# Reordering the steps of an expert feed-forward, and two more PSUM banks for the retention ahead of it

**Trace summary.** One profiled execution on the slowest core, in us unless ns is written; L12 is line 12 of the kernel. 1 busy time (PEld: TensorE's weight loads), 2 busy tenths in 40 slices (PEclk: granted clock), 3 DMA queues, 4 the chain that ended last, 5 costly groups with the idle time before them and its releaser, 6 DMA issues.

```text
span 870.8 us, 10811 instructions
## 1 busy us (share of the span) xinstructions
PE 651.9 (75%) x3605; PEld 428.6 (49%) x3605; DVE 545.5 (63%) x1219; ACT 373.1 (43%) x882; POOL 199.2 (23%) x199
## 2 busy tenths in 40 slices
PE   2655750069996776777898866989988789999898
PEld 1543320055663333336786752565666355555655
DVE  4577879738887866413437546566663567778643
ACT  4121359431115555423223213455555567767621
POOL 1111610018644534540002001132222201100000
PEclk8675685589998888855555558899999999999999
DMA  9300000000000000000000000000000000000000
GB/s 339 151 0 1 0 0 0 0 0 1 1 1 1 0 0 0 1 0 1 0 0 0 1 0 1 0 2 1 1 1 2 0 2 1 1 2 1 1 13 36
DMA packets 2781, 12.27 MB, mean 14 GB/s; under 512 B 432, under 2 KB 560, under 8 KB 2608
## 3 DMA queue, kind: packets, MB, share of 16 engines
q1 hardware_dynamic: 2736, 11.69, 3.5%
HBM read 10.64 MB, written 1.05 MB: 13 GB/s over the span
## 4 chain that ended last, share of the span: by engine, by line
PE 47%; DVE 20%; issue 20%; POOL 6%; ACT 4%; DMA 1%; SPq 0%; DVEq 0%; POOLq 0%; ACTq 0%
PE bank L1768 4%; PE bank L1499 3%; PE bank L1514 3%; PE bank L719 3%; PE bank L892 2%; POOL area L1035 2%; PE bank L885 2%; PE bank L1859 2%; PE bank L1815 2%; PE bank L1848 2%; PE bank L1830 2%; PE bank L307 2%; PE bank L731 2%; POOL area L1039 2%; PE bank L2137 1%
## 5 line engine op out<-in xcount | busy, mean ns | idle before, releaser
L293 POOL TENSOR_TENSOR rstd<-var,minus_half 128x4 f32<-128x4 f32 x28 | 29.3, 1045 | 352.4 <-DVE var L246 352.4
L1990 ACT ACTIVATE area<-bank,area 128x128 f32<-128x128 f32 x256 | 74.2, 402 | 5.9 <-DVE area L2044 5.9
L2044 DVE TENSOR_REDUCE area<-bank 128x4 f32<-128x512 f32 x64 | 41.1, 684 | 32.2 <-PE bank L2137 32.2
L731 PE MATMUL bank<-area 128*128 128x128 f32 x96 | 14.7, 327 | 54.7 <-DVE area L696 54.7
L307 PE MATMUL bank<-pack,xn 128*128 128x128 f32 x112 | 23.5, 348 | 39.6 <-DVE xn L263 25.3
L1755 POOL TENSOR_TENSOR area<-area 128x512 f32<-128x512 f32 x32 | 32.6, 1041 | 72.4 <-DVE area L1676 72.4
L1602 ACT ACTIVATE area<-bank,area 128x128 f32<-128x128 f32 x128 | 36.3, 376 | 28.8 <-DVE area L1685 28.8
L319 DVE SCALAR_TENSOR_TENSOR x_all<-bank,tg,x_all 128x512 f32<-128x512 f32 (+1 forms) x20 | 15.0, 749 | 47.5 <-PE bank L1217 24.0
L731 PEld LDWEIGHTS bank<-area 128*128 128x128 f32 x96 | 14.3, 241 | 55.7 <-DVE area L696 55.7
L2146 PE MATMUL bank<-pack,area 128*128 128x128 f32 x256 | 37.1, 282 | 5.8 <-ACT area L1998 5.1
L307 PEld LDWEIGHTS bank<-pack,xn 128*128 128x128 f32 x112 | 16.4, 178 | 49.9 <-issue 23.2
(11 more groups left out here) (327 smaller groups left out, 1661.6 us busy)
## 6 DMA issues: line engine op xcount, KB each, us to landing
pack<-in_pack SPq DMA_DIRECT2D x1, 4309.5 KB, 22.7
out<-x_all SPq DMA_DIRECT2D x4, 256.0 KB, 2.3
x_all<-in_x SPq DMA_DIRECT2D x1, 768.0 KB, 7.9
area<-in_cell SPq DMA_DIRECT2D x1, 768.0 KB, 9.3
area<-in_seq SPq DMA_DIRECT2D x1, 768.0 KB, 10.5
ctxT<-in_ctxT SPq DMA_DIRECT2D x1, 768.0 KB, 11.4
ctx<-in_ctx SPq DMA_DIRECT2D x1, 768.0 KB, 12.7
pack<-in_pack SPq DMA_DIRECT2D x1, 576.0 KB, 13.0
```

Of the source, the lines that this page charges most:

```text
L731: last = pe.matmul(by4(1 + k)[:, b, :], q[:, c, b * 128:b * 128 + 128], f_wT[:, 6 + c, :], start=(c == 0), stop=(c == C0 - 1))
L1990: last = act.activation(c_p[:, m % 4, g, :], by4(4 + m % 4)[:, g, :], ACT.Exp, bias=c_nmax[:, m % 4, g:g + 1])
L2044: dve.tensor_reduce(c_nmax[:, m % 4, :], by4(4 + m % 4), AX_X, ALU.max, negate=True).then_inc(l3a_max, 1)
```

**Old kernel.**

| What | Value |
|---|---|
| median of 3 runs | 872.13 us (871.16 to 873.1) |
| profiled execution, its own time | 872.58 us |
| its span | 870.8 us |
| TensorE products busy | 651.9 us (75%) |
| VectorE busy | 545.5 us (63%) |
| ScalarE busy | 373.1 us (43%) |
| GpSimd busy | 199.2 us (23%) |
| chain that ended last | PE 47%, DVE 20%, issue 20%, POOL 6% |

**Task.**

```python
x = x + tanh(g_xattn[1]) * retention(layernorm(x), ctx, ctx)
x = x + tanh(g_ffn[1]) * ffn(layernorm(x))

def ffn(x):
    xc = silu(pointwise(causal_conv3(x)))
    x1 = x + xc
    logits = x1 @ router_w.T + router_b
    top_v, top_i = lax.top_k(logits, 2)
    rw = sum(one_hot(top_i, 8) * softmax(top_v)[..., None], axis=-2)
    ye = silu(einsum('bsd,eod->bseo', x1, expert_w) + expert_b)
    combined = einsum('bse,bseo->bso', rw, ye)
    h = rmsnorm(x1 + combined @ out_w.T + out_b, norm_w)
    return h + gelu(h @ ff_down_w.T + ff_down_b) @ ff_up_w.T + ff_up_b
```

**Patch.** The end of a group in the feed-forward is split. Before, `final` put h (as a product with the identity) and the up-projection into one bank, and one update added it to x. Now TensorE transposes h right behind `down`, VectorE adds it to x (`first_part`), and only then the up-projection goes into the same bank, with an update of its own, behind the third weighting. h is scaled inside the ranking of the logits instead of behind it, and so is the shift of the next norm made there. The turn of x for group i + 2 stands at the end of step i on TensorE, and expert products stand ahead of the transposes `combined`. The constants of the expert bias are made on GpSimd instead of VectorE, and two sums of layer 3's weights move from layer 0 to the end of this layer. In the retention the sums use six banks instead of four, except the last two.

```diff
 l0f_pool:
+            l1f_const_pool(pool, ended)
 l0f_dve:
             rounded(1)
-            l1f_const_dve(dve, ended)
+        def l1a_bank(t):
+            return t % 6 if t < NG * NK - 2 else t % 6 + 2
 l1a_dve by_q:
-                                  bank[2 + (i * NK + n) % 4][:, :]...
+                                  bank[l1a_bank(i * NK + n)][:, :]...
 l1a_pe sums:
-                if i * NK + n >= 4:
-                    pe.wait_ge(l1a_m, i * NK + n - 3)
-                pe.matmul(bank[2 + (i * NK + n) % 4][:, :], W("causalT"), ...)
+                if t >= 6:
+                    pe.wait_ge(l1a_m, t - 5 if t < NG * NK - 2 else t - 3)
+                pe.matmul(bank[l1a_bank(t)][:, :], W("causalT"), ...)
 l1f_act, in a step:
                     expert(i, 1)
+                if i + 1 < NG:
+                    turn_x(i + 1)
                 if i:
                     combined(i - 1)
                 if i < NG:
                     expert(i, 2)
-                    if i + 1 < NG:
-                        turn_x(i + 1)
                     expert(i, 3)
-        def l1f_const_dve(dve, ended):
-            weights(dve, 2)
-            for k, w in enumerate(("l3_W1T", "l3_W2T")):
-                last = dve.tensor_reduce(g_sum[:, k, 0:1], W(w), AX_X, ALU.add, ...)
-            last.then_inc(l3f_sum, 1)
+        def l1f_const_pool(pool, ended):
+            weights(pool, 2)
...
 l1f_dve:
-            def ranks():
-                rank_dve(dve, ended, ..., TOP1, 3 * (nothing,))
+            def ranks(between):
+                rank_dve(dve, ended, ..., TOP1, (nothing, between, nothing))
+            def first_part(i):
+                dve.wait_ge(l1f_hT_psum, i + 1)
+                xs = group(x_all, i)
+                dve.scalar_tensor_tensor(xs, bank[6][:, :], tg[:, L1F:L1F + 1], xs,
+                                         ALU.mult, ALU.add).then_inc(l1f_part, 1)
+                dve.wait_ge(l1f_part, i + 1)
 l1f_dve, in a step:
+                if i >= 2:
+                    first_part(i - 2)
                 if i < NG:
                     weighted(i, 0)
-                if i >= 2:
-                    update_dve(dve, L1F, i - 2, 6)
                     weighted(i, 1)
                 if more:
                     l1f_taps_dve(dve, ended, i + 1)
                 if i < NG:
                     weighted(i, 2)
+                if i >= 2:
+                    update_dve(dve, L1F, i - 2, 6)
+                    weighted(i, 3)
                 if i:
                     mixed(i - 1)
-                    weighted(i, 3)
...
-                if normed_next:
-                    l1f_nshift_dve(dve, i + 2)
-                if more:
-                    ranks()
-                if i:
-                    scaled(i - 1)
+                def tail():
+                    if normed_next:
+                        l1f_nshift_dve(dve, i + 2)
+                    if i:
+                        scaled(i - 1)
                 if more:
+                    ranks(tail)
                     shares(i + 1)
+                else:
+                    tail()
+                if i == NG - 1:
+                    for k, w in enumerate(("l3_W1T", "l3_W2T")):
+                        last = dve.tensor_reduce(g_sum[:, k, 0:1], W(w), AX_X, ALU.add, ...)
+                    last.then_inc(l3f_sum, 1)
+            first_part(NG - 1)
             update_dve(dve, L1F, NG - 1, 6)
 l1f_pe:
+            def turn_h(i):
+                for b in range(GB):
+                    last = pe.transpose(by4(6)[:, b, :], e_h[:, b, :], W("ident"))
+                last.then_inc(l1f_hT_psum, 1)
             def final(i):
                 pe.wait_ge(l1f_gelu, i + 1)
+                pe.wait_ge(l1f_part, i + 1)
                 for b in range(GB):
-                    pe.matmul(by4(6)[:, b, :], e_h[:, b, :], W("ident"), start=True, stop=False)
-                    mm = pe.matmul(by4(6)[:, b, :], e_gelu[:, b, :], W("l1_upT"), start=False, stop=True)
+                    mm = pe.matmul(by4(6)[:, b, :], e_gelu[:, b, :], W("l1_upT"), start=True, stop=True)
             logits(0)
+            turn_x(1)
 l1f_pe, in a step:
                     down(i - 2)
+                    turn_h(i - 2)
...
                     final(i - 2)
-                if more:
-                    turn_x(i + 1)
...
+                    expert(i, 4)
                     combined(i, 0)
-                    expert(i, 4)
...
                     expert(i, 5)
+                    expert(i, 6)
                     combined(i, 1)
-                    expert(i, 6)
...
                     combined(i, 2)
+                if i + 2 < NG:
+                    turn_x(i + 2)
```

More of the change, by code:

```diff
@@ L841, in by_q @@
                 dve.tensor_tensor(r_m[:, b % 2, n % 2, :].rearrange("p (d h e) -> p d h e", d=DH8, h=8),
-                                  bank[2 + (i * NK + n) % 4][:, :].rearrange("p (d h e) -> p d h e", d=DH8, h=8),
+                                  bank[l1a_bank(i * NK + n)][:, :].rearrange("p (d h e) -> p d h e", d=DH8, h=8),
                                   l1a_half(r_q[:, i % 2].rearrange("p b d -> p (b d)"), n, True), ALU.mult).then_inc(l1a_m, 1)
@@ L881, in sums @@
             def sums(i, n):
+                t = i * NK + n
                 pe.wait_ge(l1a_kv, i * NK + n + 1)
-                if i * NK + n >= 4:
-                    pe.wait_ge(l1a_m, i * NK + n - 3)
-                pe.matmul(bank[2 + (i * NK + n) % 4][:, :], W("causalT"), r_kv[:, n, :], start=True, stop=True).then_inc(l1a_sum_psum, 1)
+                if t >= 6:
+                    pe.wait_ge(l1a_m, t - 5 if t < NG * NK - 2 else t - 3)
+                pe.matmul(bank[l1a_bank(t)][:, :], W("causalT"), r_kv[:, n, :], start=True, stop=True).then_inc(l1a_sum_psum, 1)
             def added(i, b):
@@ L924, in build @@
             l1f_ye_psum, l1f_ye, l1f_ys, l1f_add, l1f_quart, l1f_combT_psum, l1f_combT, l1f_out_psum, l1f_sq, \
-            l1f_ms_psum, l1f_rr, l1f_h, l1f_down_psum, l1f_gelu = (
+            l1f_ms_psum, l1f_rr, l1f_h, l1f_down_psum, l1f_gelu, l1f_hT_psum, l1f_part = (
                 sem(f"l1f_{n}") for n in "tap conv pw_psum silu x1 logit_psum shift exp ye_psum ye ys add quart "
-                "combT_psum combT out_psum sq ms_psum rr h down_psum gelu".split())
+                "combT_psum combT out_psum sq ms_psum rr h down_psum gelu hT_psum part".split())
         NE = 2 * GB
@@ L1044, in l1f_pool @@
             l3f_weights_pool(pool, ended)
-        def l1f_const_dve(dve, ended):
-            weights(dve, 2)
-            for k, w in enumerate(("l3_W1T", "l3_W2T")):
-                last = dve.tensor_reduce(g_sum[:, k, 0:1], W(w), AX_X, ALU.add, apply_absolute_value=True)
-            last.then_inc(l3f_sum, 1)
[L1052 to L1058, removed]
+        def l1f_const_pool(pool, ended):
+            weights(pool, 2)
+            ended(pool.memset(e_bias[:, :], 0.0))
+            ended(pool.tensor_copy(e_bias[0:1, :], W("l1_expertb")))
+            ended(pool.tensor_tensor(e_left[:, :], W("l1_expertb"), e_bias[0:1, :], ALU.subtract))
+            ended(pool.tensor_copy(e_bias[32:33, :], e_left[:, :]))
+            ended(pool.tensor_copy(e_mid[:, :], e_left[:, :]))
+            ended(pool.tensor_tensor(e_left[:, :], e_left[:, :], e_mid[:, :], ALU.subtract))
+            ended(pool.tensor_copy(e_bias[64:65, :], e_left[:, :]))
+            ended.straight_over()
         def l1f_taps_dve(dve, ended, i):
@@ L1087, in logits @@
                 dve.tensor_tensor(e_shift, e_logit, bc(e_max, GB, -E1), ALU.subtract).then_inc(l1f_shift, 1)
-            def ranks():
-                rank_dve(dve, ended, e_logit, e_sel, (e_wide[:, 0], e_wide[:, 1]), TOP1, 3 * (nothing,))
+            def ranks(between):
+                rank_dve(dve, ended, e_logit, e_sel, (e_wide[:, 0], e_wide[:, 1]), TOP1, (nothing, between, nothing))
+            def first_part(i):
+                dve.wait_ge(l1f_hT_psum, i + 1)
+                xs = group(x_all, i)
+                dve.scalar_tensor_tensor(xs, bank[6][:, :], tg[:, L1F:L1F + 1], xs, ALU.mult, ALU.add).then_inc(l1f_part, 1)
+                dve.wait_ge(l1f_part, i + 1)
             def shares(i):
@@ L1121, in l1f_dve @@
             logits(0)
-            l1f_nshift_dve(dve, 1)
-            ranks()
+            ranks(lambda: l1f_nshift_dve(dve, 1))
             shares(0)
@@ L1126, in l1f_dve @@
                 more = i + 1 < NG
+                normed_next = i + 2 <= NG and l1f_normed(i + 2)
+                if i >= 2:
+                    first_part(i - 2)
                 if i < NG:
                     weighted(i, 0)
-                if i >= 2:
-                    update_dve(dve, L1F, i - 2, 6)
-                if i < NG:
                     weighted(i, 1)
@@ L1136, in l1f_dve @@
                     weighted(i, 2)
+                if i >= 2:
+                    update_dve(dve, L1F, i - 2, 6)
+                if i < NG:
+                    weighted(i, 3)
                 if i:
```

(22 more changed lines are left out.)

**Predicted.** Retention was taken as bound by TensorE, the feed-forward by its borders between steps. Terms of 2 + 7 + 3 - 4.5 + 2 gave about 9.5 us less: 862.5 us, range 852 to 872.

**After the run.** Faster: a run takes 1.5% less time than it did.

The changed kernel takes 858.59 us (857.75 to 860.36), the one before 871.64 us (870.23 to 873.1): ratio 0.9853, interval 0.9828 to 0.9877, 13.0 us less. In a later comparison it was 859.69 against 870.02 us: 0.9874 (0.9852 to 0.9896), 10.3 us less. The profiled execution after has a span of 856.0 us.

What follows compares the result with a forecast made beforehand.

Steps and rivals of the forecast that it cites:

- the feed-forward's new order: Feed-forward: reordering the update, first part, turn of x and experts within and between steps was to save 7.5 us.
- The constants: Expert-bias constants moved to GpSimd: said to fall into its idle time, with no gain or loss counted.
- The retention: Retention: six banks let two more sums run ahead while VectorE rotates q; about 2 us saved at three borders.
- The inner borders: Two inner borders between feed-forward steps: VectorE's wait for the last product mostly goes, h comes earlier; 7 us less.
- The ends: Layer's end, two serial last products: transposes beside the GELU replace four pairs; about 1.5 us saved each, 3 in all.
- The turn of x at the end of a step: First three step starts: the turn, ahead of the next first experts, waits for normalised x; 1.5 us lost each, 4.5 in all.
- way to the slow side: Feed-forward borders: TensorE empty until x is turned, down and GELU late, clock falls; 878 us, chance of slower 0.17.
- The inside of the steps: Inside the feed-forward steps: the experts come sooner, which gives perhaps 2 us.

Runs made afterwards that it cites:

- the later run: The changed kernel as it is, measured again on the chip of the run without the new order: 859.69 us against 870.02 us for the kernel before.

**Why the prediction was right in its sum and wrong in its parts.**

The forecast was 862.5 us, 9.5 us less, inside a range of 852 to 872, and it put 7.5 us of the gain down to the feed-forward's new order. The measured gain is 13.0 us in one comparison and 10.3 in another. Its main cause is a different one: with the constants on GpSimd and the six banks, and the steps as before, the kernel took 863.03 us against 870.02, 7.0 us less, and adding the new order brought 3.3 more (859.69).

- **The constants were priced at nothing, and that was the step that failed.** The prediction said that they fall into GpSimd's idle time. They do, but it never asked what VectorE did in their place. There ten microseconds of constants stood in program order ahead of the maximum that the third group's rounding waits for. With only the constants moved, the stretch of layer 0 from GpSimd's first reduction to its second fell from 38.7 to 33.9 us and the kernel from 869.43 to 865.71 us. The chain of waits had named a copy of ScalarE as what held the maximum; the copy that it needs had ended 3.2 us before VectorE was free.
- **The retention was right in its mechanism and low in size.** 2 us were forecast, for three borders of 0.75 us. The retention fell by 3.35 us, from 70.3 to 66.9: 1.1 us in each of the first three groups (from one update of x to the next 14.0 us instead of 15.1), not the 0.75 us of idle time that was read from the trace. With the banks alone the kernel's time fell by 1.5 us only.
- **The inner borders, forecast at 7 us less before the cost of the turn, gave more.** A border is the time from GpSimd's last round of additions in a step to the first in the next. The two with an update in them took 15.0 and 17.1 us before, and 10.4 each with the new order but x turned inside the step: 11.3 us less. In the change as it stands they take 15.6 and 10.4, 6.1 us less; the turn of x at the first of them takes the rest, and is counted below.
- **The ends, forecast at 3 us less, gave 6.8** (28.0 to 21.2 us from the last addition to the last update), and 5.9 in the later run. The term was mis-sized: eight products in a row took 5.9 us, and the four that stay behind the first part took 2.06 us for the last but one group and 1.14 us for the last, not half of 5.9; the four transposes, 1.06 us, run beside the GELU. The 1.14 us is luck of the clock, which rose to 1.00 there; in the later run the last group's took 2.06 too.
- **The turn of x at the end of a step was seen and undersized.** 4.5 us were forecast for the first three starts; against the kernel with the turn put back inside the step they cost 2.9, 2.8 and 5.2 us, about 11 in all. The sum had priced the wait for x alone. Two experts and `down` queue behind it and run at the lower clock (granted 0.50), which the prediction named only as its way to the slow side, so that `down` began at 313.5 us with h ready at 307.0. With the turn put back the kernel took 853.79 us against 869.43, 15.6 us less. Another 1.7 and 1.4 us at the first two starts stayed even so. There the shift of the norm, now inside the ranking, lets ScalarE normalise x 1.7 and 2.0 us later, and the experts' activations stand behind that in its queue; this is read from the traces, no run has it alone.
- **The inside of the steps, forecast at 2 us less, took 1.8 us more** than before (57.2 against 55.4), though 4.1 us less than with the turn inside. The prediction counted what VectorE saves by updating x behind the third weighting, and left out who waits for that update: the experts' output product writes the same bank, and TensorE stood 7.9 us for it in all, 0.9 before. In the third step the third round of additions came 7.8 us behind the second, against 4.6. This too is read from the traces and was not run alone.

Taken together, the errors offset one another: the order was forecast at 7.5 us and brought 3.3, and what was forecast at 2 us outside the feed-forward brought 7.0. That the sum fell into the range is luck, then, and not a proof of its terms. The forecast way to the slow side, TensorE empty until x is turned, is what happened; other gains covered it.

One thing stays open. The constants alone, the banks alone and the new order alone gained 3.7, 1.5 and 0.5 us, 5.7 together; the whole is 10.3 in one comparison and 13.0 in another. Where TensorE's clock falls in the feed-forward differs with what lies ahead (132.0, 132.7 and 134.0 us for the same order of steps), and that explains some of it; the stages that the change doesn't touch vary by up to 2.8 us between executions. How much of the difference comes from each was not separated.

**What to carry to other kernels.**

When work moves from one engine to another, price the place it leaves as well as the place it goes to: idle time at the target says nothing of what waited behind it at the source. Where a wait counts on a semaphore, compare the end of the event that the count needs with the end of the waiting engine's own work before believing a named releaser. And an instruction that waits for a slow chain belongs behind everything in its queue that doesn't: one turn of x ahead of two ready products cost more than it saved. When an operation is moved back, ask who waits for it: here the update freed a bank that the next product needs.

**What the runs showed of the hardware that was not expected.**

- GpSimd needs longer for the same constants: its two subtractions of 1 x 1024 took 1.99 and 2.85 us, VectorE's 1.21 and 1.75. It also stood 6.77 us between a cast and the first subtraction, with no releaser in the profile. And one of VectorE's four roundings of 128 x 1536 there took 2.88 us, beside the second subtraction; the other three took 1.02, as all four did before. Off the path, all this cost little: the rest of layer 0 grew from 66.7 to 67.2 us. The page "Perfetto Trace Analysis" of the Trainium skill (Optimizing Scalar/DVE Operations) warns that moving work from VectorE to GpSimd might not help, since they share a port; the 2.88 us against 1.02 fit that warning. The move helped all the same, by 3.7 us of the time, because the gain lay in the order of VectorE's queue.
- The same steps of the feed-forward, in the same order, took 132.0 to 134.0 us, with the clock's fall at different places: behind a gap of 3.34 us an expert's product took 1.91 us at a granted clock of 0.50, and later ones 1.02 at 1.00.
